# Spreading output gates by DMA and ordering two value blocks ahead of the output projection

### Which function is being tuned?

```python
def _gate(x, Wsel):
    s = jax.nn.sigmoid(jnp.einsum('bsd,hed->bhse', x, Wsel))
    _, idx = jax.lax.top_k(s, K)                      # K = 2 of E = 8
    mask = jax.nn.one_hot(idx, E, dtype=s.dtype).sum(-2)
    return s * mask

gv = _gate(x, Wsel_v)
v = jnp.einsum('bsd,bhse,hedp->bhsp', x, gv, Wv)
att = jax.nn.softmax(jnp.einsum('bhsp,bhtp->bhst', q, k) / np.sqrt(P), axis=-1)
o = jnp.einsum('bhst,bhtp->bhsp', att, v)
go = _gate(x, Wsel_o)
return jnp.einsum('bhsp,bhse,hepd->bsd', o, go, Wo)
```

### Which lines change?

The matmuls with the 0/1 matrix go. The transposed gates (16 rows) are stored to DRAM and loaded again by four DMAs that repeat each row over 64 partitions, 2 MB an iteration. The reciprocal of the softmax sum is widened to 128 columns, transposed by TensorE, and multiplied into the attention output once (`scale_parts`). The first two value blocks of the next iteration run ahead of the eight projections, except at the end of a pair; their gating runs ahead of adding to `acc`. The gates' transposes wait for the ranking and for `acc`. `rank_two` moves ahead of GpSimd's four `low_outputs`.

```diff
 (sync engine)
+            def widen(it):
+                sp.wait_ge(gT_done, it + 1)
+                sp.wait_ge(wide_loaded, CREDIT + it * 64)
+                sp.dma_start(d["gates"].rearrange("h e s -> (h e) s"), gT[:, :]).then_inc(gT_stored, 16)
+                sp.wait_ge(gT_stored, CREDIT + it * 16 + 16)
+                sp.wait_ge(out_psum, CREDIT + it * KD)
+                for half in range(2):
+                    for h in range(2):
+                        rows = d["gates"][h, half * EP:(half + 1) * EP, :].rearrange("e s -> (e s)").partition_broadcast(HP)
+                        sp.dma_start(wide[half][h * HP:(h + 1) * HP].rearrange("p e s -> p (e s)"), rows).then_inc(wide_loaded, 16)
 (GpSimd, batch)
                 if coming:
                     rank_one(it + 1, ahead)
+                    rank_two(it + 1, ahead)
                 for e in range(EP):
                     low_outputs(it, e)
-                if coming:
-                    rank_two(it + 1, ahead)
 (TensorE)
             def turn_gates(it):
-                pe.wait_ge(gate_step, CREDIT + it * GATE + GATE)
+                pe.wait_ge(gates_done, it + 1)
+                pe.wait_ge(acc_done, CREDIT + it)
                 for t in range(TT):
-                    mm = pe.transpose(ps[:, GT_BANK, t * P:(t + 1) * P], out_gate[:, t, :], ident[:, :])
+                    mm = pe.transpose(ps[0:2 * E, GT_BANK, t * P:(t + 1) * P], gates[:, t, 2 * E:4 * E], ident[:, :])
+            def turn_shares(it):
+                pe.wait_ge(share_done, it + 1)
+                for t in range(TT):
+                    mm = pe.transpose(ps[:, SHARE_BANK, t * P:(t + 1) * P], share_wide[:, t, :], ident[:, :])
             def batch(it, j, b, more, more_pairs):
-                values(it, 0, 0)
-                values(it, 0, 1)
                 scores(it, 0)
                 scores(it, 1)
+                turn_gates(it)
...
-                turn_gates(it)
                 for c in range(TT):
                     attend(it, 1, c)
-                spread_gates(it, 0)
-                spread_gates(it, 1)
+                turn_shares(it)
                 if more or more_pairs:
                     project_raw(it + 1, 0)
-                spread_gates(it, 2)
-                if more or more_pairs:
                     project_raw(it + 1, 1)
-                spread_gates(it, 3)
+                if more:
+                    values(it + 1, 0, 0)
+                    values(it + 1, 0, 1)
                 for n in range(N):
                     project(it, j, n)
 (VectorE, batch)
-                low_gates(it)
+                add_parts(it, 0)
                 add_parts(it, 1)
+                if more or more_pairs:
+                    tops(*coming, 1)
+                scale_parts(it)
                 gate_outputs(it, 0)
                 gate_outputs(it, 1)
                 if more or more_pairs:
-                    tops(*coming, 1)
-                gate_outputs(it, 2)
-                gate_outputs(it, 3)
-                if more or more_pairs:
                     turn_raw(it + 1)
-                low_outputs(it, 0)
+                gate_outputs(it, 2, more or more_pairs)
                 if more or more_pairs:
                     swap_halves(it + 1)
+                low_outputs(it, 0)
+                gate_outputs(it, 3)
                 low_outputs(it, 1)
                 if more:
                     tops(*coming, 2)
+                low_outputs(it, 2)
                 if more or more_pairs:
                     rotate(it + 1)
-                low_outputs(it, 2)
                 low_outputs(it, 3)
...
+                if more:
+                    gate_values(it + 1, j, b + 1, 0)
                 dve.wait_ge(out_psum, CREDIT + it * KD + KD)
                 dve.tensor_tensor(acc..., ALU.add).then_inc(acc_done, 1)
```

More of the change, by code:

```diff
@@ L947, in stage_b @@
         cos, sin = sb("cos", [P, 2, S]), sb("sin", [P, 2, S])
-        spread = sb("spread", [P, BLOCKS, P], F32R)
         xT_in = sb("xT", [P, KD, S])
@@ L962, in stage_b @@
         share = sb("share", [P, 2, TT])
-        out_gate = sb("out_gate", [P, TT, P])
-        gT = sb("gT", [P, S], F32R)
+        share_wide = sb("share_wide", [P, TT, P])
+        gT = sb("gT", [2 * E, S])
+        wide_high = sb("wide_high", [P, EP, S])
         prob = [sb(f"prob{h}", [P, TT, S]) for h in range(2)]
@@ L971, in stage_b @@
         ogT = parts("ogT", [P, EP, S])
-        consts_loaded, consts_done, zero_done = sem("consts_b_loaded"), sem("consts_b_done"), sem("zero_done")
+        wide = (ogT[1][:, :, :].bitcast(F32), wide_high[:, :, :])
+        share_step, gT_stored, wide_loaded = sem("share_step"), sem("gT_stored"), sem("wide_loaded")
         tables_loaded, scores_loaded, acc_loaded = sem("tables_loaded"), sem("scores_loaded"), sem("acc_loaded")
@@ L983, in stage_b @@
         pT_psum, pT_high, pT_low, pv_psum = sem("pT_psum"), sem("pT_high"), sem("pT_low"), sem("pv_psum")
-        gate_step, gT_psum, gT_high, gT_low = sem("gate_step"), sem("gT_psum"), sem("gT_high"), sem("gT_low")
-        part_moved, oT_done, spread_psum, og_done = sem("part_moved"), sem("oT_done"), sem("spread_psum"), sem("og_done")
+        share_done, share_psum, gT_psum, gT_done = sem("share_done"), sem("share_psum"), sem("gT_psum"), sem("gT_done")
+        part_moved, oT_done, scaled, og_done = sem("part_moved"), sem("oT_done"), sem("scaled"), sem("og_done")
         oT_high, oT_low0, oT_low1 = sem("oT_high_done"), sem("oT_low0_done"), sem("oT_low1_done")
@@ L990, in stage_b @@
         VSUM = 2 * 2 * 3
-        GATE = 3
         TOPS, RANK = 4, 13
@@ L995, in stage_b @@
         PAIR_BANK = (4, 6, 4, 6)
-        SPREAD_BANK = (6, 2, 4, 2)
+        GATED, GATED_BANK = 5, (0, 1, 3, 2)
+        SHARE_BANK, SCALED_BANK = 3, 2
         ATTEND_BANK = (4, 5)
-        GT_BANK = 6
+        GT_BANK = 7
         HALVES = list(range(NROT // 2, NROT)) + list(range(NROT // 2))
@@ L1008, in _ @@
         def _(sp):
-            for s in (v_psum, s_psum, out_psum, acc_done, vsum_done, og_done, xT_low, gate_step, top_done, rank_step):
+            for s in (v_psum, s_psum, out_psum, acc_done, vsum_done, scaled, wide_loaded, gT_stored, xT_low, top_done, rank_step):
                 sp.sem_inc(s, CREDIT)
@@ L1018, in load_xT @@
                 sp.dma_start(xT_in[:, :, :].unsqueeze(1), d["xT"][bass.ds(b, 1)].rearrange("b p k s -> p b k s")).then_inc(xT_loaded, 16)
+            def widen(it):
+                sp.wait_ge(gT_done, it + 1)
+                sp.wait_ge(wide_loaded, CREDIT + it * 64)
+                sp.sem_inc(held, 1)
+                sp.dma_start(d["gates"].rearrange("h e s -> (h e) s"), gT[:, :]).then_inc(gT_stored, 16)
+                sp.wait_ge(gT_stored, CREDIT + it * 16 + 16)
+                sp.wait_ge(out_psum, CREDIT + it * KD)
+                sp.sem_inc(held, 1)
+                for half in range(2):
+                    for h in range(2):
+                        rows = d["gates"][h, half * EP:(half + 1) * EP, :].rearrange("e s -> (e s)").partition_broadcast(HP)
+                        sp.dma_start(wide[half][h * HP:(h + 1) * HP].rearrange("p e s -> p (e s)"), rows).then_inc(wide_loaded, 16)
             def pair(j, more):
+                sp.wait_ge(xT_low, CREDIT + j * NB + 1)
+                load_xT(1)
+                widen(j * NB)
                 if more:
@@ L1024, in pair @@
                     load_weights(j + 1)
-                with sp.Fori(0, NB - 1) as b:
-                    sp.wait_ge(xT_low, CREDIT + j * NB + b + 1)
-                    load_xT(b + 1)
+                with sp.Fori(0, NB - 2) as r:
+                    sp.wait_ge(xT_low, CREDIT + j * NB + r + 2)
+                    load_xT(r + 2)
+                    widen(j * NB + r + 1)
+                sp.wait_ge(xT_low, CREDIT + j * NB + NB)
+                load_xT(0)
                 if more:
@@ L1031, in pair @@
                     load_scores(j + 1)
-                sp.wait_ge(xT_low, CREDIT + j * NB + NB)
-                load_xT(0)
+                widen(j * NB + (NB - 1))
             def load_scores(j):
                 sp.dma_start(scores_in[:, :, :].unsqueeze(1), d["scores"][bass.ds(j, 1)].rearrange("j p b t c -> p j (b t) c")).then_inc(scores_loaded, 16)
-            sp.dma_start(vg[:, 0:2, :, :].rearrange("p t e n -> p (t e n)"), d["spread"]).then_inc(consts_loaded, 16)
             load_xT(0)
@@ L1133, in rank_three, with rank_four @@
                 above(it, CREDIT + it * RANK + 7, 2, left[:, :, :])
-            def rank_four(it, b):
+            def rank_four(it, b, used=None):
                 step = CREDIT + it * RANK + 10
@@ L1141, in rank_four @@
                 pool.wait_ge(rank_step, step + 3)
-                pool.wait_ge(gate_step, CREDIT + it * GATE)
+                if used is not None:
+                    pool.wait_ge(vg_done, used * 4 + 4)
+                    pool.wait_ge(gT_psum, used + 1)
                 pool.sem_inc(held, 1)
@@ L1183, in batch @@
```

(105 more changed lines are left out.)

### What did one profiled run look like?

The page is one execution under the profiler, slowest core; times in us unless marked ns, Lnnn a source line. Parts: engine busy times, 40 slices in busy tenths (PEclk is TensorE's granted clock), DMA queues, the critical chain, the costliest instruction groups (busy, mean ns, idle before and its releaser), DMA issues. The chain is left out here.

```text
span 4000.8 us, 55127 instructions
## 1 busy us (share of the span) xinstructions
PE 3711.5 (93%) x16048; PEld 2540.9 (64%) x16048; DVE 3238.1 (81%) x3752; ACT 2026.0 (51%) x3758; POOL 2740.5 (68%) x2876
## 2 busy tenths in 40 slices
PE   6999999998579999999999999999999999999786
PEld 3444444443357777777777777777777777777676
DVE  6999989989558787878787878787777878787698
ACT  5666667666344544454444445454445454444443
POOL 4887878777566676676677667667667667766354
PEclk9999999999889999999999999999999999999899
DMA  2110111101130010010001001001001000000111
GB/s 77 53 69 14 61 63 69 42 32 58 37 126 16 10 45 10 16 39 16 10 16 39 16 16 39 10 10 45 16 10 41 14 13 19 11 16 11 34 42 37
DMA packets 53665, 131.91 MB, mean 33 GB/s; under 512 B 4222, under 2 KB 33790, under 8 KB 47072
## 3 DMA queue, kind: packets, MB, share of 16 engines
q1 hardware_dynamic: 52560, 127.02, 8.8%
q0 software_dynamic: 1040, 4.19, 0.3%
HBM read 114.16 MB, written 17.04 MB: 33 GB/s over the span
## 5 line engine op out<-in xcount | busy, mean ns | idle before, releaser
L384 POOL TENSOR_TENSOR state<-state,c_rows 128x1024 f32<-128x1024 f32 x256 | 604.5, 2364 | 218.1 <-DVE state L848 215.8
L1358 ACT ACTIVATE prob<-ps_b,negmax 128x512 f32<-128x512 f32 x512 | 346.1, 686 | 660.4 <-DVE negmax L1477 660.4
L848 DVE TENSOR_TENSOR_SCAN state<-dA,ps_a 128x1024 f32<-128x1024 f32 x256 | 585.0, 2285 | 50.0 <-PE ps_a L524 24.8
L1471 DVE TENSOR_TENSOR vg<-ps_b,gates 128x1024 f32<-128x1024 f32 x256 | 313.4, 1224 | 252.7 <-PE ps_b L1196 237.9
L1085 POOL TENSOR_TENSOR qk_full<-vg 128x512 f32<-128x512 f32 x256 | 329.8, 1288 | 252.8 <-DVE vg L1471 252.8
L715 ACT ACTIVATE dA<-dt,a_neg 128x511 f32<-128x511 f32 x512 | 338.3, 712 | 311.9 <-DVE state L848 310.1
L524 PE MATMUL ps_a<-state,ident 128*128 128x512 f32 x1024 | 482.2, 593 | 0.4 <-POOL state L384 0.4
L1098 POOL TENSOR_TENSOR ogT_low<-prob,ogT_high 128x512 fp32r<-128x512 f32 x256 | 324.4, 1301 | 208.0 <-ACT ogT_high L1391 208.0
L1194 PE MATMUL ps_b<-wv_high,xT_high 128*128 128x512 f32 x1024 | 415.0, 405 | 8.5 <-DVE vg L1471 6.7
L1194 PE MATMUL ps_b<-ogT_high,wo_high 128*128 128x512 f32 x1024 | 411.1, 401 | 11.1 <-DVE ogT_low L1523 10.9
L1196 PE MATMUL ps_b<-ogT_high,wo_low 128*128 128x512 f32 x1024 | 406.2, 397 | 0.0
(11 more groups left out here) (243 smaller groups left out, 8668.7 us busy)
## 6 DMA issues: line engine op xcount, KB each, us to landing
xT<-xT_scratch SPq DMA_DIRECT2D x65, 512.0 KB, 3.3
c_rows<-c_scratch SPq DMA_DIRECT2D x32, 1024.0 KB, 5.3
wv<-in_wv SPq DMA_DIRECT2D x8, 1024.0 KB, 4.9
wo<-in_wo SPq DMA_DIRECT2D x8, 1024.0 KB, 7.0
x_in<-in_x SPq DMA_DIRECT2D x8, 512.0 KB, 4.5
x_a<-in_x SPq DMA_DIRECT2D x8, 512.0 KB, 7.0
x_scratch<-x_a SPq DMA_DIRECT2D x8, 512.0 KB, 2.8
xT_scratch<-x2T SPq DMA_DIRECT2D x8, 512.0 KB, 2.7
```

The costliest lines, as they stand in the source:

```text
L384: pool.tensor_tensor(state, state, c_rows[:, n, :].unsqueeze(1).to_broadcast([P, HALF, S]), ALU.mult).then_inc(hc_done, 1)
L848: dve.tensor_tensor_scan(h[s % RING][:, :, :].rearrange("p c s -> p (c s)"), dA[s % RING][:, :, :].rearrange("p c s -> p (c s)"), ps[:, DB ...
L1358: act.activation(prob[h][:, t, :], ps[:, score_bank(t) + h, :], ACT.Exp, bias=negmax[:, t, h:h + 1], accum_out=total[:, h, t:t + 1]).then_ ...
```

### How long did it take before?

| what | value |
|---|---|
| median of 3 executions | 4006.93 us (4005.36 to 4009.26) |
| profiled execution, its own time | 4002.68 us |
| its span | 4000.8 us |
| PE busy | 3711.5 us (93%) |
| DVE busy | 3238.1 us (81%) |
| POOL busy | 2740.5 us (68%) |
| ACT busy | 2026.0 us (51%) |
| PE busy in the stretch 3600 to 3700 us (stage B) | 99.11 of 100 us, granted clock 1.00 |
| DVE busy in the same stretch | 77.80 us |
| gating one pair of value blocks on DVE (L1471), mean | 1224 ns |
| loading the 1024 KB of c_rows by DMA, issue to landing | 5.3 us |

### Did it help?

The edit cost 1.2% of the run time.

The changed kernel takes 4052.65 us (4043.73 to 4059.67, four executions) against 4006.14 us before: 1.0116 times the time, 95% interval 1.01 to 1.0133. It is slower by some 47 us. The profiled execution has a span of 4051.7 us against 4000.8 us.

The account below looks back on a forecast made before the run. TensorE was taken to bound stage B (busy 99.11 of 100 us). From 4007 us, 28 us (0.5 us over 56 iterations) came off and 5 us for pair ends was added: about 3984 us, range 3940 to 4030.

Parts of the forecast that it names:

- What PE saves: TensorE, each stage B iteration: eight gate-spreading matmuls (2.3 us) leave, four divisor transposes (0.6 us) come; 1.7 us less.
- Where the new wait lies: TensorE's gates' transposes, after the scores: they wait for the ranking, then VectorE's value-block gating and sum into acc, 1.22 us each.
- How long it is: Third maximum search to end of gates: 5.3 to 6.0 us, not 6.7; TensorE stalls 0.9 to 1.5 us an iteration.
- What a wait does to the clock: TensorE's stall of 0.9 to 1.5 us an iteration was counted without any term for the clock.
- Cover at pair ends and DMA: Each pair's last projection starts about 0.6 us later, 5 us in all; DMAs, about 11 us, have some 16 us.
- The other way out: VectorE and GpSimd contention makes ranking 1 us later, stall outgrows saving by 0.5 us an iteration: about 4040 us; slower 0.20.

### Why the prediction failed

I had forecast 3984 us, faster with a chance of 0.67; measured is 4052.65 us, slower.

**What PE saves: right.** Eight matmuls less and four transposes more were to take 1.7 us from an iteration. With the new wait removed by moving the sum into acc ahead of the gating, an interval falls from 39.96 to 38.38 us: 1.6 us, and the kernel takes 3904.38 us.

**Where the new wait lies: right.** The gates' transposes were to wait for the ranking, one gating and the sum into acc. They do, 126.8 us in all. This is the main cause of the result: with only the sum and the gating exchanged on VectorE's list, 148 us go: the wait of 126.8 us and some 20 us of slower clock behind it.

**How long it is: wrong, and this is the step that failed.** I said that the steps of the ranking collide less than before, and took 5.3 to 6.0 us from the third search for a maximum to the end of the gates, where the trace had 6.7. Measured is 6.6 us. I had said that the low part of the queries and keys would meet another step of the ranking. It met the same one, the subtraction ahead of the last comparison: 1.32 us before and 1.32 after, where it takes 0.41 alone. Only the rotation met another step, and no shorter one in the end: before, the first subtraction took 1.22 us beside it instead of 0.41; now the comparison behind it takes 1.34 us instead of 0.53, 0.81 us more either way. The search itself also came 0.2 us late: 6.9 us ahead of the end of the scores (2027.49 and 2034.36, their last matmul at 2034.04 and the 0.32 us that it holds TensorE), where I had placed it 7.05 us ahead (2019.1 and 2026.15). TensorE stood still for 2.3 us where I had 0.9 to 1.5, so the saving of 1.6 us became a loss of 0.75 us. The trace of before gave 6.7 us for that chain; a gain by fewer collisions had no row behind it. That this chain sets the wait shows with the ranking searched earlier and the sum left in its place: the wait falls to 0.8 us and the time to 3956.04 us. With 6.7 us kept, TensorE would have gone on about 2028.4 on the old time scale instead of 2027.83, 0.6 us later, and the sum would have been 4007 + 56 x 0.6 + 5, about 4045 us, before any fall of the clock.

The Trainium skill, SBUF — State Buffer, "Who interferes with whom", says that a VectorE operation with both inputs in SBUF and a GpSimd operation that reads SBUF exclude each other for the whole instruction, and whoever starts first goes first. By that rule the trace agrees: the stretched steps end just behind the VectorE operation that was running (rotation over at 2029.49, comparison at 2029.88).

**What a wait does to the clock: left out.** I counted a stop of TensorE at its own length. In 13 of 48 intervals inside pairs the granted clock falls from 2.4 to 1.2 GHz about the end of the stop and 1.5 us more are lost, 20 us in all. With the stop gone no interval inside a pair has it; with a stop of 2.8 us ahead of the projections, in the kernel with the value blocks put back (4114.48 us), 47 of all 63 intervals are longer by about 1.5 us. The Trainium skill, TensorE: Matmul & The Clock Gate, "What's actually happening", says that the array's clock is halved or full by how busy the engine has been of late; these runs agree.

**Cover at pair ends and DMA.** I put 5 us on the pair ends; no loss shows there, two intervals take 83.4 us against 83.5. The DMAs I put at nothing, and that held: loads of 16 KB instead of 512 KB leave the time at 4048.66 us.

**The other way out** that I named, 0.5 us an iteration slower and about 4040 us through contention of VectorE and GpSimd, is what happened, with 0.75 us in place of 0.5 and the clock on top. I gave it one chance in five.

### What carries over to other kernels?

When work is taken off the bounding engine and other work is moved away from a place where it covered a wait, write down what each engine's list has ahead of the new wait: an operation that is ready (the sum into acc) can stand behind one that isn't (the gating), and exchanging the two was worth 148 us. Take a chain of small steps on two contending engines at the length that the trace shows, since collisions avoided in one place come back in another. Price a new stop of the matmul engine, when it is as long as the 2.3 us here, above its own length: here a quarter of such stops cost 1.5 us more.

### What did the runs show of the hardware?

A stop of TensorE of 2.27 us, in a stream that is otherwise busy, was followed by half the granted clock in 14 of 56 cases; one of 2.8 us in 47 of 63, in the kernel with the value blocks put back. Stops of 0.8 us, with the ranking searched earlier, and of 1.55 us, at the seven pair ends of the kernel before, brought none. Inside a pair each fall cost about 1.5 us. Why it strikes only some iterations with the same stop was not tested.

A GpSimd step of the ranking that started during a VectorE operation of 128x1024 took 1.22 to 1.34 us instead of 0.41 to 0.53; when the list was changed so that VectorE met another step, the chain was as long as before (6.6 against 6.7 us).

Loads of 2 MB in an iteration of 40.7 us left the compute engines' times as they were: with them, and with loads cut to 64 KB, PE's wait was 126.8 us, and its busy time was 3625.3 and 3623.2 us.
